# One of 68 columns of node rows fetched by ScalarE instead of GpSimd, one transfer per row

### Which function is being tuned?

```python
h = (x_flat @ W_gat).reshape(M, HEADS, NUM_EXPERTS)
src = jnp.concatenate([edge_index[0], loops])
dst = jnp.concatenate([edge_index[1], loops])
a_src = (h * att_src).sum(-1)
a_dst = (h * att_dst).sum(-1)
e = jax.nn.leaky_relu(a_src[src] + a_dst[dst], negative_slope=0.2)
e_max = jax.ops.segment_max(e, dst, num_segments=M)
ee = jnp.exp(e - e_max[dst])
denom = jax.ops.segment_sum(ee, dst, num_segments=M)
alpha = ee / (denom[dst] + 1e-16)
msg = h[src] * alpha[:, :, None]
agg = jax.ops.segment_sum(msg, dst, num_segments=M)
...
hh = jax.nn.gelu(x @ W1[ei] + b1[ei], approximate=False)
out = out + g[..., None] * (hh @ W2[ei] + b2[ei])
```

### Which lines change?

GpSimd gathers 67 columns of a chunk instead of 68. The last column is fetched by ScalarE: it copies the 128 node numbers of that column into one partition (`lists`), loads them into registers 16 at a time, and issues one transfer of one row for each. The rows of chunk c+1 are fetched in the body of chunk c, 64 ahead of the Gelu and 64 between the last Gelu and the Exp. ScalarE's loop over chunks is written out. The gathers of a chunk count on one semaphore instead of two, and VectorE waits for it and for the four of the rows.

```diff
+BY_ROW = 1
+LISTED = 16
+ROW_SEMS = 4
...
-                for t in range(TC):
+                for t in range(TC - BY_ROW):
                     pool.indirect_dma_start(G[b][:, t, :], None, node_rows,
                                             bass.IndirectOffsetOnAxis(ap=src[b][:, t:t + 1], axis=0)
-                                            ).then_inc(s_g[b][2 * t // TC], 16)
+                                            ).then_inc(s_g[b], 16)
...
         @block.scalar
         def _(act):
+            def list_rows(c):
+
+                b = c % 2
+                act.wait_ge(s_dec, c + 1)
+                if c >= 2:
+
+                    act.wait_ge(s_math, c - 1)
+                act.dma_start(lists[:, :], src[b][:, TC - 1:TC]).then_inc(s_list, 16)
+                act.wait_ge(s_list, 16 * c + 16)
+
+            def fetch_rows(c, first, size):
+
+                b = c % 2
+                for p in range(first, first + size, LISTED):
+                    _, numbers = nc.values_load_multi_w_load_instructions(
+                        lists[0:1, p:p + LISTED], engines=[mybir.EngineType.Activation], min_val=0, max_val=NODES - 1,
+                        skip_runtime_bounds_check_because="numbers of nodes")
+                    for k in range(LISTED):
+                        act.dma_start(G[b][p + k:p + k + 1, TC - 1, :], node_rows[bass.ds(numbers[k], 1), :]
+                                      ).then_inc(s_row[b][(p + k) * ROW_SEMS // P], 16)
+
+            list_rows(0)
+            fetch_rows(0, 0, P)
             act.wait_ge(s_w, 64)
+            BEFORE = 64
 
             def body(b, i):
                 c = 2 * i + b
+                if not last_of(b, i):
+                    list_rows(c + 1)
+                    fetch_rows(c + 1, 0, BEFORE)
                 for k in range(EXPERTS * HB):
...
                     act.activation(hid[:, k, :], hbank[k % 2][:, :], ACT.Gelu, bias=b1c[:, k:k + 1]).then_inc(s_ge, 1)
 
+                if not last_of(b, i):
+                    fetch_rows(c + 1, BEFORE, P - BEFORE)
                 act.wait_ge(s_lo, c + 1)
                 act.activation(w[:, 0, :, :], w[:, 0, :, :], ACT.Exp).then_inc(s_ex, 1)
...
-            chunks(act, body)
+            for c in range(CHUNKS):
+                body(c % 2, c // 2)
...
             def math(b, i, at):
...
-                for h in range(2):
-                    dve.wait_ge(s_g[b][h], 16 * (TC // 2) * (i + 1))
+                dve.wait_ge(s_g[b], 16 * (TC - BY_ROW) * (i + 1))
+                for q in range(ROW_SEMS):
+                    dve.wait_ge(s_row[b][q], 16 * (P // ROW_SEMS) * (i + 1))
```

More of the change, by code:

```diff
@@ L1196, in edges @@
         yo = [sb(f"yo{b}", [P, UTILES, EXPERTS * P]) for b in range(2)]
+        lists = sb("lists", [1, P], I32)
         hbank = [ps("hbank0"), ps("hbank1")]
@@ L1206, in edges @@
         s_dec = sem("s_dec")
-        s_g = [[sem(f"s_g{b}{i}") for i in range(2)] for b in range(2)]
+        s_g = [sem("s_g0"), sem("s_g1")]
         s_ad = sem("s_ad")
@@ L1225, in edges @@
         s_passed = sem("s_passed")
+        s_list = sem("s_list")
+        s_row = [[sem(f"s_row{b}{q}") for q in range(ROW_SEMS)] for b in range(2)]
         keys_prev = sorted_keys[0:SORTED, :].rearrange("(p r) o -> p (r o)", p=P)
@@ L1412, in decode @@
                 if not first_of(b, i, 2):
-                    for h in range(2):
-                        dve.wait_ge(s_g[b][h], 16 * (TC // 2) * i)
+                    dve.wait_ge(s_g[b], 16 * (TC - BY_ROW) * i)
                 st.k = 0
```

### Where does the old version spend its time?

One profiled execution on the slowest core, in us unless ns is written; L12 is line 12 of the kernel. 1 busy time (PEld: TensorE's weight loads), 2 busy tenths in 40 slices (PEclk: granted clock), 3 DMA queues, 4 the chain that ended last, 5 costly groups with the idle time before them and its releaser, 6 DMA issues. The chain is left out here.

```text
span 11670.5 us, 101072 instructions
## 1 busy us (share of the span) xinstructions
PE 4487.3 (38%) x29005; PEld 2287.0 (20%) x29005; DVE 5654.1 (48%) x15789; ACT 2138.5 (18%) x3826; POOL 4810.7 (41%) x5216
## 2 busy tenths in 40 slices
PE   6898899723222222332222223222222322222300
PEld 3555555401111111111111111111111111111100
DVE  9988898823433333334333333333333343333428
ACT  4666666400000000000000000000000000000014
POOL 2211111164444444444444444444444444444262
PEclk8999999855555555555555555555555555555555
DMA  1111111111111111111111111111111111111147
GB/s 43 52 51 47 51 48 53 56 16 22 22 29 22 22 22 22 21 21 29 22 22 22 22 22 21 28 23 22 22 22 22 21 21 30 22 22 22 28 119 236
DMA packets 537622, 419.47 MB, mean 36 GB/s; under 512 B 177554, under 2 KB 450498, under 8 KB 536642
## 3 DMA queue, kind: packets, MB, share of 16 engines
q1 hardware_dynamic: 323058, 323.88, 8.6%
q0 software_dynamic: 147552, 56.96, 5.1%
q10 hardware_dynamic: 66560, 33.56, 1.0%
HBM read 203.65 MB, written 176.72 MB: 33 GB/s over the span
## 5 line engine op out<-in xcount | busy, mean ns | idle before, releaser
L1321 POOL DMA_INDIRECT edge_G<-node_rows,edge_src x4352 | 4115.5, 946 | 4515.4 <-DVEq L1431 3208.1
L1358 PE MATMUL edge_cbank<-edge_ohh,edge_ohl 128*128 128x256 bf16 x4096 | 1483.4, 397 | 6105.3 <-DVE edge_ohh L1491 4994.5
L1491 DVE TENSOR_SCALAR edge_ohh<-edge_iob,edge_dlf 128x256 bf16<-128x256 bf16 x4096 | 1216.8, 299 | 2158.2 <-issue 2156.8
L1490 DVE TENSOR_SCALAR edge_ohl<-edge_iob,edge_dlf 128x128 bf16<-128x128 bf16 x4096 | 1103.2, 270 | 2118.0 <-issue 2082.6
L1358 PEld LDWEIGHTS edge_cbank<-edge_ohh,edge_ohl 128*128 128x128 bf16 x4096 | 433.2, 106 | 7148.7 <-DVE edge_ohh L1491 5751.7
L1338 ACT ACTIVATE edge_hid<-edge_hbank,edge_b1c 128x512 f32<-128x512 f32 x512 | 351.7, 687 | 7144.8 <-PE edge_hbank L1365 7115.3
L561 POOL TENSOR_SCALAR attn_nw<-attn_mv 128x8 f32<-128x8 f32 x64 | 90.8, 1418 | 1813.1 <-DVE attn_mv L979 1813.1
L1501 DVE TENSOR_TENSOR edge_yo<-edge_ybank,edge_b2r 128x512 f32<-128x512 f32 x256 | 177.0, 692 | 984.5 <-PE edge_ybank L1374 909.0
L859 PE MATMUL attn_score<-attn_km,attn_qT 128*64 128x512 f32 x2048 | 541.1, 643 | 176.8 <-DMA attn_km<-attn_kT 97.5
L1365 PE MATMUL edge_hbank<-edge_xt,edge_w 128*128 128x512 f32 x1024 | 569.8, 702 | 18.9 <-issue 10.4
L1374 PE MATMUL edge_ybank<-edge_w,edge_hid 128*128 128x128 f32 x4096 | 477.9, 278 | 90.4 <-ACT edge_hid L1338 63.3
(11 more groups left out here) (239 smaller groups left out, 5873.9 us busy)
## 6 DMA issues: line engine op xcount, KB each, us to landing
edge_G<-node_rows,edge_src POOLq DMA_INDIRECT x4352
expert_out<-edge_yo SPq DMA_DIRECT2D x64, 1024.0 KB
comb_ye<-expert_out SPq DMA_DIRECT2D x32, 2048.0 KB
state_rows<-edge_O SPq DMA_DIRECT2D x64, 816.0 KB, 4.5
attn_km<-attn_kT SPq DMA_DIRECT2D x2048, 16.0 KB, 1.8
attn_xin<-in_x SPq DMA_DIRECT2D x32, 512.0 KB, 4.1
attn_xres<-in_x SPq DMA_DIRECT2D x32, 512.0 KB, 5.6
x_rows<-attn_x SPq DMA_DIRECT2D x32, 512.0 KB, 3.4
```

Source lines behind the costliest of these rows:

```text
L1321: pool.indirect_dma_start(G[b][:, t, :], None, node_rows, bass.IndirectOffsetOnAxis(ap=src[b][:, t:t + 1], axis=0)).then_inc(s_g[b][2 * t ...
L1358: pe.matmul(cbank[b][:, 0:HI], ohl[:, t % RING, :], ohh[:, t % RING, :], start=(t == 0), stop=(t == HC - 1)).then_inc(s_ohp, 1)
L1490: dve.tensor_scalar(ohl[:, t % RING, :], iob[:, 0:P], dlf[:, 0, t:t + 1], None, ALU.is_equal)
L1491: dve.tensor_scalar(ohh[:, t % RING, :], iob[:, :], dlf[:, 1, t:t + 1], None, ALU.is_equal).then_inc(s_oh, 1)
```

### What were the times without the change?

| What | Value |
|---|---|
| time, median of 3 runs | 11674.0 us |
| the profiled execution: its time / its span | 11672.29 us / 11670.5 us |
| VectorE busy | 5654.1 us (48%) |
| GpSimd busy | 4810.7 us (41%) |
| TensorE busy | 4487.3 us (38%) |
| ScalarE busy | 2138.5 us (18%) |
| node-row gathers (L1321) | 4352, mean 946 ns; idle ahead of them 4515.4 us, 3208.1 us of it ended by VectorE's decode (L1431) |
| Gelu of the experts (L1338) | 512, mean 687 ns; idle ahead of them 7144.8 us |

### What did the forecast say?

VectorE was taken to set a chunk's pace in the edge stage. Rows over the gap before Exp, less the gather's saving, cost 28.1 us times 63 chunks, 1,770 us, giving 13,440 us, range 12,300 to 14,600 us.

### What happened to the run time?

Run time went up by 16.7%.

The changed kernel takes 13620.7 us (median of 8 runs, 13615.17 to 13634.72), the kernel before 11670.68 us in the same series (11660.16 to 11682.08): a ratio of 1.1672, 95% interval 1.1659 to 1.1685, 1,950 us slower. The profiled execution took 13613.57 us (span 13611.8 us).

A forecast was written before the change was run, and what follows sets the result against it.

The forecast's parts named there:

- That one gather less gives back at most 1.25 us a chunk, 80 us: GpSimd's gathers in the edge stage: one fewer saves 0.95 us and 0.30 us of issue per chunk, over 64 chunks.
- That rows between the last Gelu and Exp delay Exp beyond 14.8 us of free time, with nothing to hide it: ScalarE between last Gelu and Exp: row work exceeding 14.8 us delays Exp, the recurrences, next decode and next gathers.
- That a row costs 0.69 us there, 44.2 us for 64: Between last Gelu and Exp: 0.69 us per row, priced from SyncE's small transfers; 64 rows run 29.4 us over the gap.
- That the first 64 rows vanish in ScalarE's 113.5 us of idle time: ScalarE before the experts' layers: the first 64 row transfers should be hidden in 113.5 us of idle time.
- the forecast had 28.1: Net loss forecast per chunk: 28.1 us, the 29.4 us over the gap after the gather's saving, times 63 chunks 1,770 us.

### Why the total was right while two of its steps were wrong

The forecast was 13,440 us, in a range of 12,300 to 14,600 us; measured were 13620.7 us. The main cause of the loss is that ScalarE, which must reach the Gelu and the Exp in time, is still issuing row transfers at both places: each chunk's experts' layers start 11.6 us later (12.96 us from the end of the counts to the first Gelu, against 1.33 us), and Exp starts 16.3 us after its operand is ready instead of at once. With only the rows between Gelu and Exp fetched the kernel was 1,011 us slower than before, with only the rows ahead of the Gelu 833 us slower, and with none 88 us faster.

- **That one gather less gives back at most 1.25 us a chunk, 80 us:** right in size as far as the time shows. With 67 gathers and no rows the kernel took 11664.27 us against 11752.16 us on the same chip, 88 us (67 to 106) or 1.37 us a chunk; the written-out loop and the single semaphore are in this number too, and no trace shows in which stage it lies. In the changed kernel itself it does not show: from the first one-hot operation to the end of the counts took 99.64 us, before 99.26 us.
- **That rows between the last Gelu and Exp delay Exp beyond 14.8 us of free time, with nothing to hide it:** right as a mechanism. The free time stayed 14.79 us, and with only these rows fetched Exp was 16.38 us late and the kernel 1,011 us slower.
- **That a row costs 0.69 us there, 44.2 us for 64:** the term was mis-sized. A row is three instructions, of 37, 29 and 217 ns, and one reading of 16 numbers takes 1.28 us; 64 rows took 29.16 us, 0.46 us each. The delay was 16.3 us, not 29.4 us. SyncE's small transfers, which gave the price, move 16 partitions, not one.
- **That the first 64 rows vanish in ScalarE's 113.5 us of idle time:** wrong. The price of an instruction was taken as the same everywhere, but that idle time lies in the stretch in which GpSimd's gathers run, and there each ScalarE instruction of a row takes a step of about 1.4 us, a register move that lasts 29 ns elsewhere as much as a transfer. Three of them make 4.2 us a row, and ScalarE reaches its first Gelu only 122.6 us after its last activation. With one instruction per row, fixed row numbers in place of registers, a row took 1.38 us there and the first Gelu was as early as before the change.

That the total came out was luck: the second half was 13.1 us a chunk cheaper than forecast, the first half 13.2 us dearer (11.6 us, and 1.55 us more in the eight Gelu, which TensorE feeds at a lower granted clock behind its wait of 10.63 us: 0.52 over 3.8 us in one chunk, 0.97 through the Gelu of one before the change). Of the remaining 180 us, 63 lie in chunk 0, which has 192 rows ahead of its first Gelu and took 306.7 us instead of 215.4 up to the next chunk's first one-hot operation, 91.3 us more where the forecast had 28.1. About 80 us are the saving of a gather, which the forecast had taken off and the changed kernel's trace does not show. The rest is spread over the chunks.

The row that warned was read for one engine alone: VectorE's one-hot operations, 0.25 us long with 1.11 us of idleness "by issue" ahead of each, named no other engine as their releaser. That was taken as VectorE held up by GpSimd. ScalarE pays the same there. The trace of the kernel before had a row for it: chunk 0, whose Gelu (2439.1 to 2477.6 us) fall beside the gathers of the next chunk (2403.5 to 2488.1 us). The eight Gelu take 38.54 us there and 7.51 us in the median chunk, with idleness "by issue" ahead of these two:

```profile
2454.54 0.69 ACT L1338 ACTIVATE edge_hid<-edge_hbank,edge_b1c 128x512 f32<-128x512 f32 x1 [4.92 <-issue]
...
2470.63 0.69 ACT L1338 ACTIVATE edge_hid<-edge_hbank,edge_b1c 128x512 f32<-128x512 f32 x1 [4.90 <-issue]
```

The Trainium skill, "SBUF — State Buffer", section "SBUF: two separate sides", says that a transfer issued from the ACT or SP queue runs at full speed beside a VectorE operation that would lock GpSimd out of the port it shares with VectorE. What the trace shows is the issue and not the speed of the transfer: 217 ns with VectorE at work and no gathers, 700 ns in a step of 1.4 us beside the gathers. The Trainium skill, "DMA: Bandwidth & Descriptors", section "Issuing engines are not separate DMA queues", states that issuing on several engines saves only the time to initiate a transfer. The runs agree: without one gather a chunk the kernel was 88 us faster, 1.37 us a chunk, where the trace has 1.25 us from one gather's start to the next. The 128 issues a chunk with their register work cost 2,019 us on ScalarE.

### What carries over to other kernels?

Before work is put into an engine's idle time, look at how the small instructions of the other engines run in that stretch: if they start at a fixed step with idleness by issue, count instructions and not their durations. One indirect transfer of 128 rows costs one instruction; the same rows one by one cost 128 issues and twice as many register operations, and ScalarE, whose order here holds activations that others wait for, could not absorb them. With one instruction a row (fixed row numbers) it absorbed the first 64, and the kernel was 311 us slower instead of 1,950 us. An idle engine also keeps a table load hidden, and work put ahead of it brings that back (1.28 us at each of the two places).

### What did the runs show of the hardware?

Two things had not been expected. The first is the step: beside the gathers, instructions of ScalarE that touch no data at all, like a register move, start 1.4 us apart, as VectorE's do. In the median chunk of the kernel before VectorE's slow stretch begins about 8 us after the first gather is issued and ends about 12 us after the last, and lasts 87.7 us; ScalarE's instructions slow down and recover with it (from about 7122.7 us to 7210 us in one chunk after the change). That it takes the gathers shows in the last chunk, beside which none run: its counts take 23.94 us instead of 99.26 us, and its one-hot operations have no idleness by issue. The same line of the kernel before in a middle chunk, with gathers, and in the last one, without:

```profile
L1490 DVE TENSOR_SCALAR edge_ohl<-edge_iob,edge_dlf x64: 235/254/481, 5948.1 to 6045.8; 128x128 bf16<-128x128 bf16 x64
  issue: 32.6, 32
...
L1490 DVE TENSOR_SCALAR edge_ohl<-edge_iob,edge_dlf x64: 251/252/256, 10994.2 to 11016.8; 128x128 bf16<-128x128 bf16 x64
```

What it is in the gathers that sets the step, the making of their descriptors or their transfers, was not tried and stays open.

The second is the price of a row fetched by number away from the gathers: 37 + 29 + 217 ns of instructions, and a share in a reading of 16 numbers into registers:

```profile
L1349 ACTq TENSOR_LOAD <-edge_lists x512: 697/1284/1353, 2315.7 to 12917.9; - x171
```

1.284 us in the median, 0.08 us a number.
